# A hybrid transformer block on eight cores: key stacks written in place, one lane's transposes between two scores, and forty transposes of an identity ahead of the second attention

## The chip, the cores and the metric

The kernel runs on the eight cores of one Trainium2 chip. Every core works on two of the sixteen sequences, with no traffic between cores. The metric is the device time of the slowest core in microseconds (us); the median of the runs is compared.

## The reference

`x` is 16 sequences of 512 tokens of width 128, all in f32. Four stages, each added to its input after a layer norm (`ln`):

```python
x = x + attn_a(ln(x))     # 16 heads of 64, causal; itself returns x + out @ Wo
x = x + ffn(ln(x))        # 8 experts, top 2 by a softmax gate, all experts computed
x = x + attn_b(ln(x))     # 16 heads of 8, no mask
x = x + ffn(ln(x))        # the same weights again

def attn_b(x):            # hd = 8
    q, k, v = x @ Wq.T + bq, x @ Wk.T + bk, x @ Wv.T + bv      # split into 16 heads
    scores = einsum('bqhd,bkhd->bhqk', q, k) * hd ** -0.5
    scores = scores * exp(-alpha * abs(i - j))                  # i, j: places of query and key
    return einsum('bhqk,bkhd->bqhd', softmax(scores), v).reshape(B, T, 128) @ Wo.T + bo
```

The change touches the second attention (`attn_b`) and what stands directly around it.

## The kernel before

**Lanes and slots.** The two sequences of a core are two lanes, 0 and 1. All five engines walk through the same list of slots (`run`, a loop written out by hand); in each slot an engine issues its part for lane 0 and then for lane 1, and lane 1 is `OFFSET = 4` slots behind. A lane goes through a head, the units of attention A, a tail (projection and experts), the head of attention B (12 slots), its units, and a second tail. A unit is one score tile: 128 queries of one head against 512 keys; attention B has `UNITS = 64` a lane. Every engine's queue is in order, and the engines meet by semaphores.

**A unit of attention B.** In slot n:
- TensorE (PE) multiplies the queries by the keys of one head into one of three PSUM banks, which the scores of both lanes take in turn (`scores_b`, L1315).
- VectorE (DVE) multiplies the scores by the decay, writes them to one of four buffers in SBUF and takes the row maximum (`tensor_tensor_reduce`, L969), one slot later. This frees the bank.
- POOL subtracts from the maximum (L454).
- Three slots after the score (`LAG`), PE transposes the tile in sixteen blocks of 64x64 (`turn_b`, L1330) into one of two double banks, both lanes in one.
- ScalarE (ACT) takes the exponential of the transposed tile (L624).
- After eight units of a lane PE multiplies them with the values in 32 matmuls (`values_by_probs_b`, L1277). This comes every eighth slot for a lane, so every fourth for both. After sixteen units (four heads, a quad) PE turns the result (`turn_quad`, four 128x128 transposes, L1285) and VectorE normalises it (L948, L951); the other lane's next value product waits for that.

On PE, `both_b` orders a slot: the scores of lanes 0 and 1, the transposes of lanes 0 and 1, then the value product or quad turn. The wait of a score is in `scores_b`, with `at` the slot of the unit:

```python
before = at - 2 + l
if 0 <= before - OFFSET * (1 - l) < UNITS:
    pe.wait_ge(decayed[1 - l], scored_before(1 - l, before + 1))
```

So lane 0's score of a slot waits until VectorE has read lane 1's unit of two slots before, and lane 1's score until lane 0's unit of the slot before has been read.

**Stacks and pads.** A head has 8 features only. Queries and keys are each split into a high and a low part, and the products of parts are stacked along the partitions: four repeats of 8 rows are 32 rows a head, 128 rows a quad. SyncE (SP) copies them from `qk_parts` to `q_stack` and `k_stack`, which share the tile `parts`, with eight DMAs of 64 KB a quad and lane (`stack`, L384): each writes 16 adjacent partitions, 2 rows of 2 KB each. The stacks of quads 0 are issued when VectorE has split queries and keys (`halves_ready`). A score uses 64 of the 128 rows, which hold two heads, so the rows of the other head must be zero on the key side: POOL makes two padded copies `k_pad` of the key stack for each quad (`pad_keys`, L435, a multiplication by a 0/1 column), and the score waits for `k_padded`. The first pads stand in the last two slots of the head, the later ones behind the shifts of slots 10 and 12 of the quad before. A lane's four slots on one half of the rows are the other lane's four slots on the other half.

**Ahead of it.** In the head of attention B, PE transposes the input (L1071), computes queries and keys (L1139) and values (`value_b`, L1144). Then nothing is left for PE until the first stack has landed. In `run`, POOL's part of slot 69 is lane 0's `tail_a` slot 1 (nothing in it now) ahead of lane 1's last normalise of attention A (L445), which PE's last transposes of attention A (L1220) wait for. The two tails after attention A keep `k_pad` idle; in attention A it holds the split keys (`k_hi`, `k_lo`).

Of the kernel before, what the change touches and what calls it, by code (L numbers as in the profile page):

```python
# [19 lines left out]
P = 128  # L20
TILES = SEQ // P
# [64 lines left out]
HEAD_SLOTS = [8, PAD_FIRST_AT + 2]  # L86
UNIT_SLOTS = [UNITS + LAG[A] + 1, UNITS + LAG[B] + 1]
# [14 lines left out]
def unit_b(n):  # L102

    quad, half, head, tile = n // (2 * GROUP), n // GROUP % 2, n // 2 % QUAD, n % 2
    return quad, head, 2 * half + tile


def hybrid_kernel(nc, x, wq_t, wk_t, wv, wo, bwq_t, bbq, bwk_t, bbk, bwv_t, bbv, bwo_t, bbo, alpha,
# [5 lines left out]
    with ctx:  # L114
        def sb(name, shape, dt=f32):
            return ctx.enter_context(nc.sbuf_tensor(name, shape, dt))
# [19 lines left out]
        decay = sb("decay", [P, DIAGONALS * P])  # L136
        head_rows, pair_rows = sb("head_rows", [P, QUAD]), sb("pair_rows", [P, 2])
        order = sb("order", [P, TILES, EXPERTS])
# [44 lines left out]
        q_stack, k_stack = [t[:, 0:QUADS, :] for t in parts], [t[:, QUADS:QUADS + 2, :] for t in parts]  # L183
        k_pad = sbs("k_pad", [P, K_SLOTS, SEQ], f32r)
        k_hi, k_lo = [t[:, 0:2, :] for t in k_pad], [t[:, 2:4, :] for t in k_pad]
# [56 lines left out]
        qkb_psum, qkb_plain, qkb_hi, halves_ready = sems("qkb_psum"), sems("qkb_plain"), sems("qkb_hi"), sems("halves_ready")  # L242
        stacked, k_padded = [[sem(f"stacked{l}{g}") for g in range(QUADS)] for l in LANES], sems("k_padded")
        values_zeroed, values_padded = sems("values_zeroed"), sems("values_padded")
# [99 lines left out]
        def _(sp):  # L344
# [9 lines left out]
            sp.dma_start(decay[:, :], c_lag).then_inc(l_const, 16)  # L354
            sp.dma_start(head_rows[:, :], c_head).then_inc(l_const, 16)
            sp.dma_start(order[:, :, :], c_order).then_inc(l_const, 16)
# [14 lines left out]
            def stack(l, g):  # L371

                if g == 0:

                    sp.wait_ge(halves_ready[l], 2)
                if g >= 2:

                    sp.wait_ge(k_padded[l], 2 * (g - 1))
                k_place = QUADS + g % 2
# [21 lines left out]
        def _(pool):  # L401
# [22 lines left out]

            def pad_keys(l, g, which):

                if (g, which) == (0, 0):
                    pool.wait_ge(alpha_ready, 2)
                pool.wait_ge(stacked[l][g], 2 * REPS * 16)
                pad = 2 * g + which  # L430
                if pad >= K_SLOTS:

                    pool.wait_ge(sb_done[l], 2 * GROUP * (g - 2) + 2 * GROUP)
                hold(pool, pool_passed)
                nc.gpsimd.tensor_scalar(k_pad[l][:, pad % K_SLOTS, :], k_stack[l][:, g % 2, :].bitcast(f32), pair_rows[:, which:which + 1], 1.0,  # L435
                                        ALU.mult, ALU.mult).then_inc(k_padded[l], 1)

# [37 lines left out]

            def tail_a(l, k):
                if k == NORM_AT[A] + 1:
                    inverse_deviation(l, A, 1)

            def head_b(l, k):  # L480
                if k == 1:
                    inverse_deviation(l, B, 0)
                    pad_values(l)
                if k == 5:
                    second_input(l)
                if k >= PAD_FIRST_AT:
                    pad_keys(l, 0, k - PAD_FIRST_AT)

            def full_step_b(l, n):
                step_b(l, n)  # L490

                for which, at in enumerate(PAD_AT):
                    if n >= at and (n - at) % (2 * GROUP) == 0 and (n - at) // (2 * GROUP) + 1 < QUADS:
                        pad_keys(l, (n - at) // (2 * GROUP) + 1, which)

# [7 lines left out]

            run(head_a, step_a, tail_a, head_b, full_step_b, tail_b)

# [215 lines left out]
        def _(dve):  # L721
# [14 lines left out]
            def prepare_b():  # L736

                dve.wait_ge(l_const, 16 * 4)
                nc.vector.tensor_scalar(neg_alpha[:, :], neg_alpha[:, :], -1.0, None, ALU.mult).then_inc(alpha_ready, 1)
                nc.vector.tensor_tensor(pair_rows[:, :], head_rows[:, 0:2], head_rows[:, 2:4], ALU.add).then_inc(alpha_ready, 1)  # L740
                dve.wait_ge(l_attn_b, 16 * 8)
                nc.vector.tensor_scalar(bq_bias[:, :], bq_bias[:, :], HD ** -0.5, None, ALU.mult).then_inc(bias_ready, 1)
# [306 lines left out]
        def _(pe):  # L1049
# [91 lines left out]
            def value_b(l):  # L1141
# [121 lines left out]
            def values_by_probs_b(l, r):  # L1263

                pe.wait_ge(ptb_ready[l], GROUP * (r + 1))
                g, half = r // 2, r % 2

                if r % 2 == l:
                    if l == 0 and r == 0:
                        pe.wait_ge(vb_ready[1], 1)  # L1270
                    else:
                        pe.wait_ge(hb_ready[1 - l], (r + l) // 2)
                else:
                    pe.wait_ge(ob_ready[1 - l], r + l)
                for j in range(TILES):
                    for hh in range(QUAD):
                        mm = nc.tensor.matmul(shared_bank[ROW * hh:ROW * hh + ROW, HALF * half:HALF * half + HALF], v_b[l][:, j, QUAD * g + hh:QUAD * g + hh + 2, :].rearrange("p h c -> p (h c)"),  # L1277
                                              probs_tb[l][:, (QUAD * r + hh) % PT_SLOTS_B, j, :], start=(j == 0), stop=(j == TILES - 1))
                mm.then_inc(pvb_done[l], 1)
# [8 lines left out]
            def scores_b(units):  # L1288

                for l, n in units:  # L1290
# [180 lines left out]
```

## Time and profile before

| | |
|---|---|
| median of 3 runs | 413.79 us (413.62 to 429.32) |
| the profiled execution: its own time | 414.68 us |
| its span, first to last instruction, slowest core (6) | 412.8 us |
| spans of the eight cores | 409.1 to 412.8 us |
| busy PE, ACT, DVE, POOL | 343.0, 262.9, 248.1, 184.1 us |
| mean granted TensorE clock of the cores | 0.946 to 0.958 |
| second attention: first score to last value product | about 245 to 372 us |

Busy is the time in which an engine has an instruction running. A busy PE is not a PE at its peak, as matmuls are pipelined and overlap. The granted clock is given as a share of TensorE's 2.4 GHz: 0.50 is 1.2 GHz. In the timeline a row "x16" merges sixteen instructions of one form, and its duration goes from the first start to the last end; what stands in brackets is the idle time of the engine before it and what ended it.

### The profile page before, as it was taken

The page shows a single profiled execution, that of the slowest core. Times are in us where ns is not written, and L with a number is a line of the kernel's source. Part 1 is how long each engine was busy: PE and PEld are TensorE (multiplying, and loading weights), DVE is VectorE, ACT ScalarE, POOL GpSimd, SP SyncE. Part 2 cuts the span into 40 slices and gives each one's busy share as a digit, 9 for nine tenths or more (in the row PEclk, how much of TensorE's full clock was granted, in tenths as well). Part 3 has the DMA queues.
Part 4 walks back from the last instruction along what each step waited for, and adds up shares of the span by engine and source line. Part 5 has one row for each costly group of instructions (what it writes and reads, how often), then busy time and mean ns, then how long its engine had stood idle before and what let it go on. Part 6 is the DMA issues. An engine that isn't in the chain of part 4 may idle for free. (4 is left out here: it accounts for less than half of the span.)

```text
span 412.8 us, 10761 instructions; the slowest of 8 cores (409.1 to 412.8 us)
## 1 busy us (share of the span) xinstructions
PE 343.0 (83%) x3700; PEld 257.1 (62%) x3700; DVE 248.1 (60%) x998; ACT 262.9 (64%) x700; POOL 184.1 (45%) x299
## 2 busy tenths in 40 slices
PE   1498898899889988999999826978878788787996
PEld 1365665666566656668989514656656666665885
DVE  2675655655565554531587836677777777735584
ACT  1358998999999999871166303566565665662364
POOL 1614444434444444440101518887897896740000
PEclk9996999999999999999999975599999999998699
DMA  7710000000000000000000066551000000000001
GB/s 176 208 41 2 2 1 2 2 2 2 1 2 2 4 2 2 0 3 2 2 0 2 0 97 102 97 91 30 2 2 2 2 4 2 2 2 2 1 2 51
DMA packets 11510, 9.80 MB, mean 24 GB/s; under 512 B 2848, under 2 KB 8896, under 8 KB 11456
## 3 DMA queue, kind: packets, MB, share of 16 engines
q1 hardware_dynamic: 10112, 8.25, 9.9%
q10 hardware_dynamic: 1344, 0.85, 0.8%
q8 instruction: 30, 0.49, 0.5%
q14 instruction: 24, 0.20, 0.1%
HBM read 4.38 MB, written 0.52 MB: 12 GB/s over the span
## 5 line engine op out<-in xcount | busy, mean ns | idle before, releaser
L445 POOL TENSOR_SCALAR units<-units,inverse_sum 128x128 f32<-128x128 f32 (+3 forms) x128 | 66.4, 532 | 98.2 <-DVE inverse_sum L881 98.0
L624 ACT ACTIVATE probs_t<-R 128x512 f32<-128x512 f32 x128 | 69.8, 596 | 58.9 <-PE R L1330 56.5
L454 POOL TENSOR_SCALAR units<-units,max_b 128x512 f32<-128x512 f32 x128 | 87.4, 695 | 25.8 <-DVE max_b L969 22.6
L892 DVE CUSTOM_DVE_ANT_0 units<-R,causal 128x128 f32<-128x128 f32 (+3 forms) x128 | 57.9, 485 | 61.9 <-issue 29.7
L584 ACT ACTIVATE units<-units,neg_max 128x128 f32<-128x128 f32 (+3 forms) x128 | 72.6, 574 | 5.4 <-DVE neg_max L892 5.3
L969 DVE CUSTOM_DVE_ANT_0 units<-R,decay 128x512 f32<-128x512 f32 x86 | 57.6, 688 | 24.1 <-issue 17.5
L1315 PE MATMUL R<-k_pad,parts 64*128 64x512 f32 x86 | 35.8, 536 | 20.5 <-DVE max_b L969 12.7
L571 ACT ACTIVATE probs_t<-R 128x128 f32<-128x128 f32 (+3 forms) x128 | 49.4, 444 | 5.0 <-PE R L1220 4.9
L1330 PEld LDWEIGHTS R<-ident,units 64*128 64x128 f32 x1024 | 47.4, 148 | 5.8 <-issue 2.0
L1201 PE MATMUL R<-k_pad,parts 64*128 64x384 f32 (+3 forms) x384 | 49.2, 351 | 0.6 <-ACT probs_t L571 0.5
L1330 PE MATMUL R<-ident,units 64*128 64x64 f32 x1024 | 47.9, 233 | 0.4 <-POOL units L454 0.2
L1220 PE MATMUL R<-ident,units 64*128 64x64 f32 x640 | 34.1, 228 | 12.6 <-DVE neg_max L892 10.0
L1220 PEld LDWEIGHTS R<-ident,units 64*128 64x128 f32 x640 | 28.8, 140 | 21.6 <-issue 14.9
L1173 PE MATMUL O<-probs_t,tokens 128*64 128x512 f32 (+3 forms) x256 | 38.0, 438 | 1.6 <-issue 1.6
L1201 PEld LDWEIGHTS R<-k_pad,parts 64*128 64x128 f32 x384 | 31.4, 190 | 11.5 <-issue 7.3
L969 DVE CUSTOM_DVE_ANT_0 units<-O,decay 128x512 f32<-128x512 f32 x42 | 28.9, 688 | 14.3 <-issue 14.3
L411 POOL TENSOR_TENSOR rstd<-var_eps,minus_half 128x4 f32<-128x4 f32 x8 | 8.2, 1026 | 62.4 <-DVE var_eps L774 62.4
L1277 PE MATMUL O<-probs_t,heads_a 128*32 128x256 f32 x512 | 31.3, 385 | 1.1 <-DVE tokens L951 0.8
L1315 PEld LDWEIGHTS R<-k_pad,parts 64*128 64x128 f32 x86 | 13.8, 201 | 28.9 <-issue 25.9
L1173 PEld LDWEIGHTS O<-probs_t,tokens 128*64 128x64 f32 x256 | 17.8, 136 | 19.7 <-issue 15.6
L1315 PE MATMUL O<-k_pad,parts 64*128 64x512 f32 x42 | 22.4, 534 | 7.6 <-DVE max_b L969 5.7
L584 ACT ACTIVATION_READ_ACCUMULATOR units<-units,neg_max 128x1 f32 x128 | 27.0, 211 | 0.0
(145 smaller groups left out, 594.1 us busy)
## 6 DMA issues: line engine op xcount, KB each, us to landing
parts<-heads_a SPq DMA_DIRECT2D x64, 64.0 KB, 2.4
heads_a<-in SPq DMA_DIRECT2D x2, 512.0 KB, 11.0
tokens<-in SPq DMA_DIRECT2D x2, 256.0 KB, 5.8
probs_t<-in ACTq DMA_DIRECT2D x2, 256.0 KB, 7.2
probs_t<-in SPq DMA_DIRECT2D x2, 256.0 KB, 9.4
wo_sb<-in SPq DMA_DIRECT2D x1, 512.0 KB, 13.4
out<-tokens SPq DMA_DIRECT2D x4, 128.0 KB, 1.9
decay<-in SPq DMA_DIRECT2D x1, 448.0 KB, 6.2
```

Of the source, the lines that this page charges most:

```text
L445: nc.gpsimd.tensor_scalar(probs_a[l][:, m % P_SLOTS[A], 0:cols], probs_a[l][:, m % P_SLOTS[A], 0:cols], inverse_sum[l][:, m:m + 1], 1.0, A ...
L454: nc.gpsimd.tensor_scalar(logits_b[l][:, m % P_SLOTS[B], :], logits_b[l][:, m % P_SLOTS[B], :], -1.0, max_b[l][:, m:m + 1], ALU.mult, ALU. ...
L571: nc.scalar.activation(probs_t[l][:, h % PT_SLOTS_A, 0:i + 1, P * i:P * i + P].rearrange("p j (a c) -> p a j c", a=2), turned_halves(l, A, ...
L584: nc.scalar.activation(probs_a[l][:, e % P_SLOTS[A], 0:cols], probs_a[l][:, e % P_SLOTS[A], 0:cols], ACT.Exp, scale=-1.0, bias=neg_max[l][ ...
L624: nc.scalar.activation(probs_tb[l][:, t // 2 % PT_SLOTS_B, :, P * (i % 2):P * (i % 2) + P].rearrange("p j (a c) -> p a j c", a=2), turned_ ...
L892: nc.vector.tensor_tensor_reduce(out=probs_a[l][:, n % P_SLOTS[A], 0:cols], in0=scores_bank(l, n)[:, 0:cols], in1=causal[:, SEQ - cols:SEQ ...
L969: nc.vector.tensor_tensor_reduce(out=logits_b[l][:, e % P_SLOTS[B], :], in0=single_bank(l, e), in1=decay[:, first:first + SEQ], scale=1.0, ...
L1173: mm = nc.tensor.matmul(O[l][DK * hh:DK * hh + DK, P * j:SEQ], v_a[l][:, j, DK * (h % V_HEADS):DK * (h % V_HEADS) + DK], probs_t[l][:, h % ...
L1201: mm = nc.tensor.matmul(scores_bank(l, n)[:, 0:cols], q[rows, slot, queries], k[rows, slot, 0:cols], start=(which == 0), stop=(which == 2))
L1220: mm = nc.tensor.transpose(to[:, half, HALF_P * j:HALF_P * j + HALF_P], of[rows, P * j:P * j + P], ident[rows, rows])
L1315: nc.tensor.matmul(single_bank(l, n), q_stack[l][rows, g, P * i:P * i + P], k_pad[l][rows, (2 * g + hh % 2) % K_SLOTS, :], start=True, sto ...
L1330: mm = nc.tensor.transpose(to[:, half, HALF_P * j:HALF_P * j + HALF_P], of[rows, P * j:P * j + P], ident[rows, rows])
```

## The change

- **Stacks written in place.** The rows of a quad are interleaved: a DMA now writes every eighth partition from 2r + pair on (16 rows), so that the lower 64 partitions hold the first head of each pair and the upper 64 the second. The key rows go straight into the padded key tile, slot 2 (g mod 2) + pair, whose other rows stay zero. `k_pad` becomes a part of the tile `parts`. POOL's pads (`pad_keys`), their mask (`pair_rows`, `head_rows` and its DMA) and the waits for them are gone. POOL zeroes `k_pad` once a lane (`zero_keys`), in slot 1 of `tail_a`. A stack of quad 2 or 3 waits for the scores of the quad two before it, and the order of the stacks on SP changes.
- **Head order.** Heads of a quad are taken in the order 0, 2, 1, 3, so a lane again keeps one half of the rows for four slots.
- **Order in a slot.** `both_b` issues lane 0's score, the transposes of both lanes, lane 1's score, then the rest.
- **Forty transposes** of the identity by itself on PE, after lane 1's `value_b`, into a bank that nothing reads before it is overwritten.

```diff
-PAD_FIRST_AT = 10
-PAD_AT = [10, 12]
+HEAD_ORDER = [0, 2, 1, 3]
+CLOCK_TURNS = 40
-STACK_AT = [0, 5, 7, 23]
+STACK_AT = [0, 5, 16, 32]
...
-        parts = sbs("parts", [P, QUADS + 2, SEQ], f32r)
+        parts = sbs("parts", [P, QUADS + 2 + K_SLOTS, SEQ], f32r)
-        k_pad = sbs("k_pad", [P, K_SLOTS, SEQ], f32r)
+        q_stack, k_pad = [t[:, 0:QUADS, :] for t in parts], [t[:, QUADS + 2:, :] for t in parts]
...
             def stack(l, g):
                 if g == 0:
                     sp.wait_ge(halves_ready[l], 2)
+                    sp.wait_ge(keys_zeroed[l], 1)
                 if g >= 2:
-                    sp.wait_ge(k_padded[l], 2 * (g - 1))
+                    sp.wait_ge(sb_done[l], 2 * GROUP * (g - 1))
-                for two in range(2):
-                    feats = slice(ROW * g + 2 * HD * two, ROW * g + 2 * HD * two + 2 * HD)
-                    for r in range(REPS):
-                        first, q_half, k_half = HALF_P * two + 2 * HD * r, r // 2, 2 + r % 2
-                        sp.dma_start(parts[l][first:first + 2 * HD, g:k_place + 1:k_place - g, :].bitcast(f32),
+                for r in range(REPS):
+                    for pair in range(2):
+                        first, k_place, q_half, k_half = 2 * r + pair, QUADS + 2 + 2 * (g % 2) + pair, r // 2, 2 + r % 2
+                        feats = slice(ROW * g + 2 * HD * pair, ROW * g + 2 * HD * pair + 2 * HD)
+                        sp.dma_start(parts[l][first:P:HD, g:k_place + 1:k_place - g, :].bitcast(f32),
                                      qk_parts[l][feats, q_half:k_half + 1:k_half - q_half, :]).then_inc(stacked[l][g], 16)
...
-            def pad_keys(l, g, which):
...
+            def zero_keys(l):
+                pool.wait_ge(sa_done[l], UNITS)
+                nc.gpsimd.memset(k_pad[l].bitcast(f32), 0.0).then_inc(keys_zeroed[l], 1)
...
             def tail_a(l, k):
+                if k == 1:
+                    zero_keys(l)
...
+            def keep_clock():
+                for k in range(CLOCK_TURNS):
+                    nc.tensor.transpose(duo[2][:, 0, P * (k % TILES):P * (k % TILES) + P], ident[:, :], ident[:, :])
...
-                    if n % (2 * GROUP) in (0, 2):
-                        pe.wait_ge(k_padded[l], 2 * g + hh + 1)
...
-                    rows = slice(HALF_P * (hh // 2), HALF_P * (hh // 2) + HALF_P)
-                    nc.tensor.matmul(single_bank(l, n), q_stack[l][rows, g, P * i:P * i + P], k_pad[l][rows, (2 * g + hh % 2) % K_SLOTS, :],
+                    rows = slice(HALF_P * (hh % 2), HALF_P * (hh % 2) + HALF_P)
+                    nc.tensor.matmul(single_bank(l, n), q_stack[l][rows, g, P * i:P * i + P], k_pad[l][rows, 2 * (g % 2) + hh // 2, :],
                                      start=True, stop=True).then_inc(sb_done[l], 1)
...
             def both_b(n):
-                scores_b([(l, n[l]) for l in LANES if n[l] < UNITS])
+                scores_b([(0, n[0])] if n[0] < UNITS else [])
                 turn_lanes_b(dict(enumerate(n)), n[0])
+                scores_b([(1, n[1])] if n[1] < UNITS else [])
                 for l in LANES:
                     rest_b(l, n[l])
...
                 if k == 7:
                     value_b(l)
+                    if l == LANES[-1]:
+                        keep_clock()
```

## Rows read from the trace of the kernel before

**Rows 1.** Windows: stretch, sum, busy PE PEld DVE ACT POOL, granted clock, DMA share, GB/s.

```profile
180.00:200.00 20.00, 19.95 (x172) 15.81 (x169) 4.56 (x21) 5.35 (x14) 2.77 (x4) 1.00 0.00 1
255.00:260.00 5.00, 4.58 (x52) 3.84 (x54) 3.58 (x11) 2.38 (x5) 3.96 (x6) 0.50 0.64 107
...
242.00:243.00 1.00, 0.00 (x0) 0.00 (x0) 0.00 (x0) 0.00 (x0) 0.00 (x0) 0.74 0.61 100
266.00:267.00 1.00, 1.00 (x20) 0.56 (x16) 0.31 (x2) 0.90 (x2) 1.00 (x3) 0.81 0.61 105
```

**Rows 2.** Timeline, one slot: start, duration, engine, line, operation, count, [idle before, releaser].

```profile
283.93 0.47 PE L1315 MATMUL O<-k_pad,parts 64*128 64x512 f32 x1 [0.52 <-DVE max_b L969]
...
284.24 0.68 PE L1330 MATMUL R<-ident,units 64*128 64x64 f32 x16
...
284.57 0.69 DVE L969 CUSTOM_DVE_ANT_0 units<-O,decay 128x512 f32<-128x512 f32 x1 [0.18 <-issue]
...
285.19 0.69 DVE L969 CUSTOM_DVE_ANT_0 units<-R,decay 128x512 f32<-128x512 f32 x1
...
285.42 0.47 PE L1315 MATMUL R<-k_pad,parts 64*128 64x512 f32 x1 [0.50 <-DVE max_b L969]
```

**Rows 3.** Timeline of PE, four slots from value product to value product.

```profile
302.90 1.93 PE L1277 MATMUL O<-probs_t,heads_a 128*32 128x256 f32 x32
...
309.27 0.50 PE L1315 MATMUL R<-k_pad,parts 64*128 64x512 f32 x2 [0.49 <-DVE max_b L969]
...
310.19 1.93 PE L1277 MATMUL O<-probs_t,heads_a 128*32 128x256 f32 x32
...
312.06 0.49 PE L1315 MATMUL O<-k_pad,parts 64*128 64x512 f32 x1
```

**Rows 4.** Timeline, first slots with both lanes, at the low clock.

```profile
249.78 0.76 PE L1315 MATMUL O<-k_pad,parts 64*128 64x512 f32 x1 [1.80 <-POOL k_pad L435]
...
264.06 0.80 PE L1315 MATMUL R<-k_pad,parts 64*128 64x512 f32 x2
...
265.64 2.27 PE L1277 MATMUL O<-probs_t,heads_a 128*32 128x256 f32 x32
...
267.84 0.49 PE L1315 MATMUL O<-k_pad,parts 64*128 64x512 f32 x1
```

**Rows 5.** Timeline of PE, slots in which only lane 1 has scores.

```profile
363.98 0.49 PE L1315 MATMUL O<-k_pad,parts 64*128 64x512 f32 x1
...
363.98 0.98 PE L1330 MATMUL R<-ident,units 64*128 64x64 f32 x18
...
364.77 0.47 PE L1315 MATMUL R<-k_pad,parts 64*128 64x512 f32 x1
...
365.56 0.48 PE L1315 MATMUL R<-k_pad,parts 64*128 64x512 f32 x1
```

**Rows 6.** Timeline, PE's last work ahead of the second attention.

```profile
236.46 1.05 PE L1144 MATMUL O<-bv_sb,probs_t 128*128 128x128 f32 x8
```

**Rows 7.** Timeline, the turn of a quad.

```profile
286.34 0.65 PE L1285 MATMUL O<-ident,probs_t 128*128 128x128 f32 x4
```

**Rows 8.** Timeline of stacks and first pads; last line: the DMAs of line 384.

```profile
236.60 11.57 SPq L384 DMA_DIRECT2D parts<-heads_a  x18
...
243.75 1.36 POOL L435 TENSOR_SCALAR k_pad<-parts,pair_rows 128x512 fp32r<-128x512 f32 x2 [8.79 <-DMA parts<-heads_a]
...
248.85 0.69 POOL L435 TENSOR_SCALAR k_pad<-parts,pair_rows 128x512 fp32r<-128x512 f32 x1 [0.40 <-DVE max_b L969]
...
DMA to landing us min/median/max: 2.3/2.4/3.8
```

**Rows 9.** Timeline, POOL's last normalise of attention A, its waiter, and a memset.

```profile
184.70 0.69 POOL L445 TENSOR_SCALAR units<-units,inverse_sum 128x512 f32<-128x512 f32 x1 [0.38 <-DVE inverse_sum L881]
...
185.44 0.33 PEld L1220 LDWEIGHTS R<-ident,units 64*128 64x128 f32 x8 [0.18 <-POOL units L445]
...
226.46 1.00 POOL L459 MEMSET heads_a<- 128x1088 f32 x1
```

More of the change, by code:

```diff
@@ L79 @@
 PRODUCT_AT = [0, 0, 1, 2, 3, 3, 4, SCALE_GAP + 1]
-PAD_FIRST_AT = 10
-PAD_AT = [10, 12]
+HEAD_ORDER = [0, 2, 1, 3]
+CLOCK_TURNS = 40
 GROUP_AT, KEEP_AT, TURN_AT, NORMALISE_AT = 1, 3, 4, 5
-STACK_AT = [0, 5, 7, 23]
+STACK_AT = [0, 5, 16, 32]
 HALF_P = P // 2
-HEAD_SLOTS = [8, PAD_FIRST_AT + 2]
+HEAD_SLOTS = [8, 12]
 UNIT_SLOTS = [UNITS + LAG[A] + 1, UNITS + LAG[B] + 1]
@@ L102, in unit_b @@
 def unit_b(n):
-    quad, half, head, tile = n // (2 * GROUP), n // GROUP % 2, n // 2 % QUAD, n % 2
+    quad, half, head, tile = n // (2 * GROUP), n // GROUP % 2, HEAD_ORDER[n // 2 % QUAD], n % 2
     return quad, head, 2 * half + tile
@@ L136, in hybrid_kernel @@
         decay = sb("decay", [P, DIAGONALS * P])
-        head_rows, pair_rows = sb("head_rows", [P, QUAD]), sb("pair_rows", [P, 2])
         order = sb("order", [P, TILES, EXPERTS])
@@ L178, in hybrid_kernel @@
         probs_a, logits_b = units, units
-        parts = sbs("parts", [P, QUADS + 2, SEQ], f32r)
+        parts = sbs("parts", [P, QUADS + 2 + K_SLOTS, SEQ], f32r)
         q_hi, q_lo = [t[:, 0:2, :] for t in parts], [t[:, 2:4, :] for t in parts]
         x_hi, x_lo = [t[:, 4, :] for t in parts], [t[:, 5, :] for t in parts]
-        q_stack, k_stack = [t[:, 0:QUADS, :] for t in parts], [t[:, QUADS:QUADS + 2, :] for t in parts]
-        k_pad = sbs("k_pad", [P, K_SLOTS, SEQ], f32r)
+        q_stack, k_pad = [t[:, 0:QUADS, :] for t in parts], [t[:, QUADS + 2:, :] for t in parts]
         k_hi, k_lo = [t[:, 0:2, :] for t in k_pad], [t[:, 2:4, :] for t in k_pad]
@@ L242, in hybrid_kernel @@
         qkb_psum, qkb_plain, qkb_hi, halves_ready = sems("qkb_psum"), sems("qkb_plain"), sems("qkb_hi"), sems("halves_ready")
-        stacked, k_padded = [[sem(f"stacked{l}{g}") for g in range(QUADS)] for l in LANES], sems("k_padded")
+        stacked, keys_zeroed = [[sem(f"stacked{l}{g}") for g in range(QUADS)] for l in LANES], sems("keys_zeroed")
         values_zeroed, values_padded = sems("values_zeroed"), sems("values_padded")
@@ L354, in _ @@
             sp.dma_start(decay[:, :], c_lag).then_inc(l_const, 16)
-            sp.dma_start(head_rows[:, :], c_head).then_inc(l_const, 16)
             sp.dma_start(order[:, :, :], c_order).then_inc(l_const, 16)
@@ L423, in second_input @@
                                         ALU.add).then_inc(bo_added[l], 1)
-            def pad_keys(l, g, which):
[L427 to L436, printed above, removed]
+            def zero_keys(l):
+                pool.wait_ge(sa_done[l], UNITS)
+                nc.gpsimd.memset(k_pad[l].bitcast(f32), 0.0).then_inc(keys_zeroed[l], 1)
             def step_a(l, n):
@@ L485, in head_b @@
                     second_input(l)
[L486 to L494, printed above, removed]
             def tail_b(l, k):
@@ L502, in round_weights @@
                 nc.gpsimd.tensor_scalar(hi[:, :], raw, 1.0, 1.0, ALU.mult, ALU.mult).then_inc(weights_hi, 1)
-            run(head_a, step_a, tail_a, head_b, full_step_b, tail_b)
+            run(head_a, step_a, tail_a, head_b, step_b, tail_b)
         @block.scalar
@@ L736, in prepare_b @@
             def prepare_b():
-                dve.wait_ge(l_const, 16 * 4)
+                dve.wait_ge(l_const, 16 * 3)
                 nc.vector.tensor_scalar(neg_alpha[:, :], neg_alpha[:, :], -1.0, None, ALU.mult).then_inc(alpha_ready, 1)
-                nc.vector.tensor_tensor(pair_rows[:, :], head_rows[:, 0:2], head_rows[:, 2:4], ALU.add).then_inc(alpha_ready, 1)
                 dve.wait_ge(l_attn_b, 16 * 8)
@@ L1277, in values_by_probs_b @@
                         mm = nc.tensor.matmul(shared_bank[ROW * hh:ROW * hh + ROW, HALF * half:HALF * half + HALF], v_b[l][:, j, QUAD * g + hh:QUAD * g + hh + 2, :].rearrange("p h c -> p (h c)"),
-                                              probs_tb[l][:, (QUAD * r + hh) % PT_SLOTS_B, j, :], start=(j == 0), stop=(j == TILES - 1))
+                                              probs_tb[l][:, (QUAD * r + HEAD_ORDER.index(hh)) % PT_SLOTS_B, j, :], start=(j == 0), stop=(j == TILES - 1))
                 mm.then_inc(pvb_done[l], 1)
@@ L1311, in scores_b @@
                         pe.wait_ge(decayed[l], n - len(single_banks) + 1)
-                for l, n in units:
-                    g, hh, i = unit_b(n)
-                    rows = slice(HALF_P * (hh // 2), HALF_P * (hh // 2) + HALF_P)
-                    nc.tensor.matmul(single_bank(l, n), q_stack[l][rows, g, P * i:P * i + P], k_pad[l][rows, (2 * g + hh % 2) % K_SLOTS, :],
+                    rows = slice(HALF_P * (hh % 2), HALF_P * (hh % 2) + HALF_P)
+                    nc.tensor.matmul(single_bank(l, n), q_stack[l][rows, g, P * i:P * i + P], k_pad[l][rows, 2 * (g % 2) + hh // 2, :],
                                      start=True, stop=True).then_inc(sb_done[l], 1)
```

1 line of the change is left out of this document (removed).

## The prediction

> **What bounds the kernel now.** I read the page first (busy times, the forty slices), then the windows, then the timeline of the second attention, where all parts of the change but one lie. Before it, from 180 to 200 us, TensorE has no gap: 19.95 of 20 us [rows 1]. There a stall on PE is paid in full.
>
> In the second attention no engine is full. Look at one slot, in which both lanes' score matmuls go out together [rows 2]: scores at 283.93, sixteen transposes from 284.24, VectorE on lane 0 at 284.57 and, 0.62 later, on lane 1 at 285.19; the next scores at 285.42, after 0.50 us in which PE waited for VectorE. Score to VectorE is 0.64, VectorE to score 0.85, so the loop is 1.49 us. It is the chain bank, score, VectorE, bank: three banks take the scores of the two lanes in turn, so each score needs the score three places ahead of it to be read. As PE's queue is in order, and the pair stands ahead of the transposes, the later of the two waits holds all sixteen transposes back.
>
> Every fourth slot has a product with the values (V below) [rows 3]: scores at 309.27, V at 310.19, next scores at 312.06. So V follows its scores by 0.92 and takes 1.87, and such a slot (2.79) is full on PE. From V to V are 7.29 us for four slots (302.90 to 310.19). From slot 13 (267.84 [rows 4]) to lane 1's last score in slot 67 (365.56 [rows 5]) are 54 slots in 97.7 us, 7.24 per four.
>
> **The clock.** PE ends its last work ahead of the second attention at 237.51 and stands still; in 242 to 243 the granted clock falls to the 1.2 GHz level (mean 0.74) and comes back to 2.4 GHz only in 266 to 267 [rows 1, 6], during the first V (265.64 [rows 4]). Between, PE was busy 4.58 of 5 us (255 to 260) at 0.50 [rows 1]. Slots 4 to 12 run there: from 249.78 to 264.06 eight slots of 1.785, V 1.58 after its scores, and the V slot 3.78 [rows 4].
>
> **The change, part by part.**
>
> *Scores with the transposes between.* Call lane 0's score of a slot S0, lane 1's S1. PE now issues S0, transposes, S1, then the rest. S1 waits for lane 0's unit of the slot before, S0 for lane 1's unit two slots back. What does S0 with its sixteen transposes take? Where the scores of lane 0 have run out, exactly this pattern stands in the trace: 363.98, 364.77, 365.56, so 0.79 each, transposes starting beside the score [rows 5]. Where S0 had to wait I take the 0.92 of the slot above [rows 3]. S1 to V: between 0 and the 0.31 from scores to transposes [rows 2], I take 0.16. S1 and the next S0 use opposite halves of the array, as the pair did, and go together. Follow four slots a (with V), b, c, d, from S0a = 0 after a wait:
> a: S1 0.92, V 1.08 to 2.94; VectorE on lane 1 from 1.56.
> b: S0 2.94, S1 3.73; VectorE 3.58 and 4.37.
> c: S0 3.73, S1 4.52; VectorE, now without a gap (0.62 apart), 4.99 and 5.61.
> d: S0 waits for VectorE's 4.37 + 0.85 = 5.22; S1 6.14; VectorE 6.23 and 6.85.
> next a: S0 waits for 5.61 + 0.85 = 6.46.
> Four slots take 6.46 where they took 7.24. Over 54 slots, 13.5 x 0.78 = 10.5 us less. Against it: a turn of four heads (0.65 us [rows 7]) follows S1d; it was hidden in PE's idle 0.50. Now 6.46 - 6.14 = 0.32 hide it, 0.33 are left, and there are six inside the loop (three a lane): 2.0 us. Together -8.5. Were every S0 and transposes 0.92, the same table gives 6.64 and a quad costs 0.68: -4; were all 0.79, 6.33: -10.
>
> *The first, slow slots.* At 1.2 GHz the loop is 1.785 and S0 to S1 at most 1.58. A slot takes half of their sum, 1.68 (d above: two scores must fit between a score and the one that frees its bank): eight slots 13.5 for 14.3, -0.8; the V slot +0.2 for S1.
>
> *No pads.* POOL's sixteen pads go. In the loop POOL has room, and I count nothing there. At the start they stood in the path: lane 1's stack has landed by 248.85, where its pad starts, and slot 4's scores start at 249.78 [rows 4, 8]: -0.9. Lane 0's start (pad at 243.75) moves as much, but slot 4 waits for lane 1. The stack's own time stays: sixteen DMAs at a pitch of 0.64 (18 issues in 11.57 us) and 2.4 to landing [rows 8] make 236.60 + 15 x 0.64 + 2.4 = 248.6. SP's issue sets the pitch; number and bytes stay, rows now lie eight partitions apart. Bounds for that: from nothing to a doubled pitch (a rival below). The new stack order puts both lanes' second quads ahead of the third ones, which wait for sixteen scores and are needed sixteen slots later, over 20 us for the 8 x 0.64 + 2.4 that they need: nothing. Two constants fewer at the start: nothing.
>
> *Zeroing the key pads.* Two memsets of 2048 columns on POOL. One of 1088 takes 1.00 [rows 9], so 1.9 each. Lane 1's falls where POOL is idle. Lane 0's stands in POOL's order ahead of lane 1's last normalise. POOL is free at 184.32 and starts that normalise at 184.70; PE's last transposes wait for it (185.44) [rows 9]. With the memset it starts at 184.32 + 1.9 = 186.2: PE stands 1.5 us, in the stretch where it has no gap. +1.5 (bounds 0, if another order of arrival lets it slip, and 1.9).
>
> *Forty transposes of the identity.* Eight 128-column products took 1.05 us [rows 6], 0.131 each, so forty take 5.2 and end at 242.8; at half clock 10.5, at 248.0. Lane 1's stack lands at 248.6; lane 0's four lone units before slot 4 hide the first, and the second costs at most about 1. I take 0. What do they buy? The clock held until 242.8 or shortly after. But then only lane 0 works, four scores and eight transposes, until 248.8, as sparse a time as the one before the fall. I expect the clock to fall again, and to be back earlier than now: from slot 4 on PE has almost no gap (1.58 of 1.68), where it had 0.42 in 5 us. If it returns in the middle of the eight slots, four of them cost 1.17 (three warm slots in 6.46 - 2.94) for 1.68, and the V slot half of its 1.0: -2.5. Bounds: 0 (as now) and -5.1 (held throughout: 8 x 0.51 + 1.0).
>
> A rule speaks against this part. In the Trainium skill, page "TensorE: Matmul & The Clock Gate", section Part 4: PE-mode transpose, it is said that the full clock does not engage for transposes, since they do not count as busy PE in the same way. By that rule the forty bring nothing; the sum with the clock as before is -8.5, and with the clock held it would be -13.6. The trace agrees in so far as a stretch rich in transposes stayed at 0.50 [rows 1].
>
> **Sum.** +1.5 - 0.9 - 0.8 + 0.2 - 2.5 - 8.5 = -11.0 on the profiled execution's 414.68 us (span 412.8): 403.7. The median of the runs shown, 413.79, lies 0.9 lower: **402.8**.
>
> **Rivals.**
> 1. *The clock returns no earlier*, with the first V: 402.8 + 2.5 = 405.3. For it: busy 4.58 of 5 us did not bring it back. Against: the new slots leave still less idle. 25%.
> 2. *The clock is held throughout*: 402.8 - 2.6 = 400.2. Against: about 6 us with little on PE. 13%.
> 3. *The new order brings little*, because another wait takes the loop's place (POOL's shift, ScalarE's banks, a later V): four slots stay near 7.24, 402.8 + 8.5 + 0.8 = 412, or between. For it: V slots were already full on PE. Against: a loop of 1.49 is crossed three times in two slots now, and PE shows 0.50 idle in each slot without V. 16%.
> 4. *Slower than before*: rows eight partitions apart make each stack DMA dearer at SP. Sixteen issues precede slot 4, so x us more on each cost 16x; from x = 0.69, a pitch of 1.33, all is eaten up, and at three times the pitch (1.92) the time is 402.8 + 20.5 = 423. For it: nothing in the trace has this pattern. Against: same rows, same bytes. 4%.
>
> **How the numbers follow.** Forecast 42%, rivals 25, 13, 16 and 4. The range from 398.5 (rival 2 with the -10 of the loop) to 411 leaves out rival 4, about half of rival 3 and some of the low end, some 2 in 10. Within 2% is about what a measurement of this kernel can tell from no change; the bound is 405.5. Below it lie most of the forecast (0.34), nearly all of rival 2 (0.12) and under half of rival 1 (0.11): faster 0.57. Slower by over 2% (422) is rival 4 beyond three times the pitch and mishaps: 0.03. The rest, 0.40, is the same.
>
> **What would show it.** V to V near 6.5 instead of 7.29; VectorE two units back to back across slots b to d; single S0, then transposes, then S1 and S0 together. Slot 4's scores at the landing of lane 1's stack, less than 0.3 after it. POOL's memset ahead of its last normalise near 184 and PE idle some 1.5 us behind it. Forty transposes ending 5 us after the value products, and the clock low for part of 245 to 262. I am wrong if V to V stays above 7, if the stacks' pitch is not 0.64, or if the clock never falls.

## Result and profile after

The changed kernel takes **399.04 us** (median of four executions, 398.40 to 399.41). The kernel before, executed once more beside it, took 416.25 us (its four: 413.62, 413.79, 416.25 and 429.32); the ratio is **0.9612 [0.9593, 0.9631]**: faster by 3.9%. Ratios, and the medians from here on, leave out the few executions that took over 1.5% longer than the fastest of their kernel, as the 429.32 did. Forecast were 402.8 us, a range of 398.5 to 411, and 0.57 for faster by over 2%.

The profile's page, the lines on the engines:

```profile
span 397.0 us, 10751 instructions; the slowest of 8 cores (391.8 to 397.0 us)
...
PE 347.6 (88%) x3740; PEld 258.7 (65%) x3740; DVE 245.1 (62%) x997; ACT 259.8 (65%) x700; POOL 176.3 (44%) x285
...
PEclk9999899999999999999999999599999999998699
```

PE is busy for 4.6 us more (343.0 before), about what the forty transposes take, in a span 15.8 us shorter: the time came out of waits. The windows that answer to [rows 1], on core 2, the slowest:

```profile
180.00:200.00 20.00, 18.61 (x164) 15.02 (x160) 4.50 (x21) 4.60 (x11) 5.77 (x5) 1.00 0.00 1
247.00:248.00 1.00, 0.69 (x7) 0.28 (x5) 1.00 (x3) 0.60 (x1) 0.90 (x2) 0.59 0.64 100
255.00:260.00 5.00, 4.93 (x79) 4.41 (x77) 4.69 (x17) 4.27 (x9) 4.84 (x8) 0.76 0.50 83
257.00:258.00 1.00, 1.00 (x19) 0.85 (x16) 0.93 (x5) 1.00 (x2) 1.00 (x2) 0.79 0.61 105
```

From 180 to 200 us PE now stands for 1.39 us. The granted clock falls in 247 to 248 (242 to 243 before) and is back in 257 to 258 (266 to 267 before). Now the loop, from one value product (L1262) to the next; score matmuls are L1295 (timeline of PE, to set against [rows 2, 3]):

```profile
293.27 1.93 PE L1262 MATMUL O<-probs_t,heads_a 128*32 128x256 f32 x32
295.13 0.49 PE L1295 MATMUL R<-parts 64*128 64x512 f32 x1
295.14 0.86 PE L1310 MATMUL R<-ident,units 64*128 64x64 f32 x14
295.82 0.47 PE L1295 MATMUL R<-parts 64*128 64x512 f32 x1
295.84 0.28 PE L1310 MATMUL R<-ident,units 64*128 64x64 f32 x2
295.93 0.47 PE L1295 MATMUL O<-parts 64*128 64x512 f32 x1
...
299.60 1.93 PE L1262 MATMUL O<-probs_t,heads_a 128*32 128x256 f32 x32
...
304.68 0.66 PE L1270 MATMUL O<-ident,probs_t 128*128 128x128 f32 x4
...
306.36 1.93 PE L1262 MATMUL O<-probs_t,heads_a 128*32 128x256 f32 x32
...
313.53 1.72 PE L1262 MATMUL O<-probs_t,heads_a 128*32 128x256 f32 x28 [0.40 <-DVE tokens L931]
```

From V (the value product) to V are 6.33 us without the turn of a quad (L1270), 6.76 with one turn, and 7.17 with the next, where V also waits 0.40 us for VectorE's normalise of the other lane (L931). Before they were 7.29, 7.41 and 7.66. Scores now stand alone, the transposes beside and between them, and up to 306.36 no row of PE has a wait in brackets. VectorE's units (L949) in the same stretch:

```profile
296.47 0.69 DVE L949 CUSTOM_DVE_ANT_0 units<-R,decay 128x512 f32<-128x512 f32 x1
...
297.08 0.69 DVE L949 CUSTOM_DVE_ANT_0 units<-O,decay 128x512 f32<-128x512 f32 x1
...
298.31 0.69 DVE L949 CUSTOM_DVE_ANT_0 units<-R,decay 128x512 f32<-128x512 f32 x1
```

They follow one another by 0.61 to 0.62 us (the one at 297.70 is left out), without a gap, as the forecast had it for slots b to d. The start of the second attention, PE, against [rows 4, 6], and SP's issues of the stacks, against [rows 8]; L1130 are the forty transposes:

```profile
237.04 1.05 PE L1124 MATMUL O<-bv_sb,probs_t 128*128 128x128 f32 x8
237.93 4.53 PE L1130 MATMUL R<-ident 128*128 128x128 f32 x40
244.34 0.46 PE L1295 MATMUL R<-parts 64*128 64x512 f32 x1 [1.88 <-DMA parts<-heads_a]
244.64 0.39 PE L1295 MATMUL O<-parts 64*128 64x512 f32 x1
244.87 0.39 PE L1295 MATMUL R<-parts 64*128 64x512 f32 x1
...
246.94 0.59 PE L1295 MATMUL O<-parts 64*128 64x512 f32 x1
...
249.45 0.80 PE L1295 MATMUL R<-parts 64*128 64x512 f32 x2 [0.92 <-DMA parts<-heads_a]
...
259.28 0.49 PE L1295 MATMUL R<-parts 64*128 64x512 f32 x1
...
260.32 1.93 PE L1262 MATMUL O<-probs_t,heads_a 128*32 128x256 f32 x32
262.19 0.49 PE L1295 MATMUL O<-parts 64*128 64x512 f32 x1
```

```profile
237.18 15.38 SPq L381 DMA_DIRECT2D parts<-heads_a  x24
```

Lane 0's score of slot 4 goes out at 246.94; the x2 at 249.45 are lane 1's of slot 4 and lane 0's of slot 5. And POOL and PE at the end of the first attention, against [rows 9]:

```profile
183.52 1.81 POOL L424 MEMSET parts<- 128x2048 f32 x1
...
185.30 0.69 POOL L433 TENSOR_SCALAR units<-units,inverse_sum 128x512 f32<-128x512 f32 x1
...
186.04 0.46 PE L1205 MATMUL R<-ident,units 64*128 64x64 f32 x8 [1.39 <-POOL units L433]
```

**Where the 15.8 us are**, between the slowest cores (6 before, 2 after), from the starts of marked instructions; "slot 4" is lane 1's first score. In the rows but the first and the last the eight cores say the same:

| stretch | before | after | gain |
|---|---|---|---|
| start to last score of attention A | 182.0 | 181.2 | 0.8 (cores lie between 180.0 and 182.0 in either kernel) |
| from there to the first Wo projection | 3.88 | 5.23 | -1.35 |
| to slot 4 | 63.9 | 63.0 | 0.9 |
| slot 4 to slot 13 | 18.06 | 12.74 | 5.3 |
| slot 13 to the last score | 97.72 | 88.49 | 9.2 |
| last score to the end | 47.3 | 46.3 | 1.0 |

### The profile page after: what moved, and what is told of

It is laid out like the page before. It is cut to its first block, busy times and chain, and to the rows that moved or that the text cites. A ratio compares the mean times of both kernels' runs of the same rounds, so it can differ in the third digit from the quotient of the medians.

```text
span 397.0 us, 10751 instructions; the slowest of 8 cores (391.8 to 397.0 us)
## 1 busy us (share of the span) xinstructions
PE 347.6 (88%) x3740; PEld 258.7 (65%) x3740; DVE 245.1 (62%) x997; ACT 259.8 (65%) x700; POOL 176.3 (44%) x285
## 4 chain that ended last, share of the span: by engine, by line
PE 67%; issue 10%; DVE 9%; ACT 5%; DMA 4%; SPq 3%; POOL 1%; DVEq 0%; ACTq 0%; POOLq 0%
PE R L1310 8%; PE O L1262 7%; PE O L1158 7%; PE R L1186 6%; PE R L1205 5%; PE O L1043 5%; PE R L1295 4%; PE O L1044 3%; PE O L1045 3%; DMA heads_a<-in 3%; PE R L1244 3%; PE R L1043 3%; SPq L381 2%; PE O L1083 2%; PE R L1044 2%
## 5 line engine op out<-in xcount | busy, mean ns | idle before, releaser
L605 ACT ACTIVATE probs_t<-R 128x512 f32<-128x512 f32 x128 | 68.6, 614 | 45.3 <-PE R L1310 45.1
L949 DVE CUSTOM_DVE_ANT_0 units<-R,decay 128x512 f32<-128x512 f32 x86 | 56.6, 687 | 17.9 <-issue 12.4
L1310 PE MATMUL R<-ident,units 64*128 64x64 f32 x1024 | 56.7, 232 | 1.3 <-POOL units L442 0.7
L1310 PEld LDWEIGHTS R<-ident,units 64*128 64x128 f32 x1024 | 49.3, 144 | 5.5 <-issue 2.1
L1186 PE MATMUL R<-parts 64*128 64x384 f32 (+3 forms) x384 | 49.2, 351 | 0.6 <-ACT probs_t L552 0.5
L1205 PE MATMUL R<-ident,units 64*128 64x64 f32 x640 | 33.9, 228 | 14.0 <-DVE neg_max L872 10.0
L1295 PE MATMUL R<-parts 64*128 64x512 f32 x86 | 40.9, 508 | 4.6 <-DMA parts<-heads_a 2.8
L1205 PEld LDWEIGHTS R<-ident,units 64*128 64x128 f32 x640 | 28.9, 140 | 22.9 <-issue 14.8
L1186 PEld LDWEIGHTS R<-parts 64*128 64x128 f32 x384 | 31.4, 190 | 11.3 <-issue 7.6
L949 DVE CUSTOM_DVE_ANT_0 units<-O,decay 128x512 f32<-128x512 f32 x42 | 28.8, 687 | 8.6 <-issue 8.6
L1262 PE MATMUL O<-probs_t,heads_a 128*32 128x256 f32 x512 | 30.9, 382 | 1.2 <-DVE tokens L931 1.2
L1158 PEld LDWEIGHTS O<-probs_t,tokens 128*64 128x64 f32 x256 | 17.8, 136 | 19.7 <-issue 15.9
L1295 PEld LDWEIGHTS R<-parts 64*128 64x128 f32 x86 | 16.6, 199 | 14.3 <-DVE max_b L949 7.2
L1262 PEld LDWEIGHTS O<-probs_t,heads_a 128*32 128x32 f32 x512 | 15.6, 109 | 12.6 <-issue 3.6
```

The source lines that it names most:

```text
L605: nc.scalar.activation(probs_tb[l][:, t // 2 % PT_SLOTS_B, :, P * (i % 2):P * (i % 2) + P].rearrange("p j (a c) -> p a j c", a=2), turned_ ...
L949: nc.vector.tensor_tensor_reduce(out=logits_b[l][:, e % P_SLOTS[B], :], in0=single_bank(l, e), in1=decay[:, first:first + SEQ], scale=1.0, ...
L1158: mm = nc.tensor.matmul(O[l][DK * hh:DK * hh + DK, P * j:SEQ], v_a[l][:, j, DK * (h % V_HEADS):DK * (h % V_HEADS) + DK], probs_t[l][:, h % ...
L1186: mm = nc.tensor.matmul(scores_bank(l, n)[:, 0:cols], q[rows, slot, queries], k[rows, slot, 0:cols], start=(which == 0), stop=(which == 2))
L1205: mm = nc.tensor.transpose(to[:, half, HALF_P * j:HALF_P * j + HALF_P], of[rows, P * j:P * j + P], ident[rows, rows])
L1310: mm = nc.tensor.transpose(to[:, half, HALF_P * j:HALF_P * j + HALF_P], of[rows, P * j:P * j + P], ident[rows, rows])
```

## Experiments

Ratios are to the kernel before, run on the same chip beside it. "Start" is first score to first V, "loop" first V to last score, "tail" last score to end. Before: start 19.9 to 21.0, loop 99.5 to 100.8, tail 44.9 to 47.3. After: 15.4 to 16.0, 90.3 to 90.4, 42.5 to 46.3.

**The order of a slot alone.** The kernel before, with only this:

```diff
 def both_b(n):
-    scores_b([(l, n[l]) for l in LANES if n[l] < UNITS])
+    scores_b([(0, n[0])] if n[0] < UNITS else [])
     turn_lanes_b(dict(enumerate(n)), n[0])
+    scores_b([(1, n[1])] if n[1] < UNITS else [])
```

> The kernel before with one edit: lane 0's score, the transposes, then lane 1's score. Pads, stacks and the start stay. Theory 1 (the order gives most: the shorter loop in the slots at 2.4 GHz, and fuller slots at 1.2 GHz that bring the clock back before the first value product): four slots fall from 7.29 to 6.3 to 6.5 us, first value product some 4 us earlier against the first pair, time 13 to 15 us below before, ratio 0.964 to 0.969. Theory 2 (the clock's early return is owed to the forty transposes): four slots as above, but the clock low from about 242 to 266 as before; time 9 to 10 us below, ratio 0.976 to 0.979.

400.45 us, 0.9655 [0.9627, 0.9684]; start 16.2 to 16.4, loop 90.8 to 91.0. This edit gives nearly everything. The clock was low for 13.7 us and back before the first V, so its early return needs no transposes of the identity.

**The old order in the changed kernel.** The same two lines of `both_b` set back:

> The changed kernel with the old order in a slot: both scores, then the transposes. Theory 1: four slots back to 7.25 to 7.3 us, the clock back only with the first value product, 13 to 15 us slower than the changed kernel, so within 1.5 us of the kernel before, ratio 0.995 to 1.001. Theory 2 (pads and forty transposes carry part of the gain of their own): 9 to 11 us slower than the changed kernel, ratio 0.984 to 0.989.

404.56 us, 0.9736 [0.9686, 0.9785]; start 16.3 to 16.8, loop 92.8. The gain had been expected to go; most of it stayed. So another edit carries it too. It is in `scores_b`, and the diff shown ahead of the prediction left it out: two loops became one.

```diff
 def scores_b(units):
     for l, n in units:
         ... (the waits of the unit)
-    for l, n in units:
-        g, hh, i = unit_b(n)
         ... (the matmul of the unit)
```

With two loops both lanes' waits stand ahead of both matmuls; with one, each wait stands ahead of its own. (The order alone separates them too, as it calls `scores_b` once a lane.) Two runs test it.

**Old order and two loops in the changed kernel:**

> The changed kernel with the true old order: both scores' waits ahead of both scores, then the scores, then the transposes. (The run with the old order alone kept the changed kernel's waits, each directly ahead of its own score.) Theory 1 (the loop of 1.49 us lives on the joint wait, which holds both scores and the transposes for the later bank): first value product to last score back to 98 to 100 us from 90.3, first score to first value product 18 to 21 from 15.7, 12 to 14 us slower than the changed kernel, ratio 0.991 to 0.997. Theory 2 (the pads on POOL made the old slots long): the loop stays near 92.8 us as with the separate waits, ratio 0.972 to 0.977.

414.76 us, 1.0016 [1.0001, 1.003]; start 19.6 to 21.0, loop 99.9 to 101.4. The whole gain is gone, and what is left of the change (stacks in place, zeroing, head order, forty transposes) sums to nothing here. Its slots at 1.2 GHz, PE:

```profile
252.76 0.76 PE L1297 MATMUL R<-parts 64*128 64x512 f32 x1 [0.56 <-DVE max_b L949]
...
254.54 0.79 PE L1297 MATMUL R<-parts 64*128 64x512 f32 x2 [0.57 <-DVE max_b L949]
...
256.33 0.76 PE L1297 MATMUL O<-parts 64*128 64x512 f32 x1 [0.57 <-DVE max_b L949]
```

The pitch is 1.785 again, as in [rows 4], with a pair in every slot and a wait ahead of it.

**Only the two lines deleted, in the kernel before:**

> The kernel before with one edit: each score's wait directly ahead of that score; order, pads and start stay. Theory 1 (joint wait): first value product to last score falls from 99.8 to 92.5 to 93.5 us, first score to first value product from 20.9 to 16.5 to 17.5, time 10 to 12 us below before, ratio 0.972 to 0.977. Theory 2 (pads): the slots stay at 1.49, within 2 us of before, ratio 0.995 to 1.003.

401.56 us, 0.9691 [0.9643, 0.9738]; start 16.3 to 16.7, loop 92.8. PE:

```profile
289.70 1.93 PE L1277 MATMUL O<-probs_t,heads_a 128*32 128x256 f32 x32
...
292.37 0.48 PE L1313 MATMUL R<-k_pad,parts 64*128 64x512 f32 x1
293.00 0.50 PE L1313 MATMUL R<-k_pad,parts 64*128 64x512 f32 x1
...
293.67 0.48 PE L1313 MATMUL O<-k_pad,parts 64*128 64x512 f32 x1
...
294.22 0.50 PE L1313 MATMUL R<-k_pad,parts 64*128 64x512 f32 x1
...
296.36 1.93 PE L1277 MATMUL O<-probs_t,heads_a 128*32 128x256 f32 x32
```

V to V is 6.66. The scores have come apart by themselves: lane 0's goes out when its own bank is read, some 0.6 us ahead of lane 1's, and VectorE has work meanwhile. Two deleted lines are worth some 7 of the loop's 9 to 10 us; the transposes between the scores add 2.4 (92.8 to 90.4).

**Heads in order.** `HEAD_ORDER = [0, 1, 2, 3]`, all else as changed; the two scores of a slot then use the same half of the array:

> The changed kernel with the heads of a quad in the order 0, 1, 2, 3, so that a lane changes the half of the rows every two slots instead of every four, and a lane-1 score and the lane-0 score behind it lie on the same half in every second slot. If it matters that the two go together: PE loses up to 0.2 us in such slots and the loop from first value product to last score grows from 90.3 to 93 to 96 us. If VectorE sets the pace of these slots anyway, as in the table of the prediction: 90.2 to 91.2 us, time within 0.8 us of the changed kernel, ratio 0.960 to 0.964.

401.49 us, 0.969 [0.9672, 0.9708]; start 16.1 to 16.6, loop 92.8, V to V 6.49. PE:

```profile
292.10 0.49 PE L1295 MATMUL O<-parts 64*128 64x512 f32 x1 [0.27 <-DVE max_b L949]
...
294.60 1.93 PE L1262 MATMUL O<-probs_t,heads_a 128*32 128x256 f32 x32
...
298.66 0.49 PE L1295 MATMUL R<-parts 64*128 64x512 f32 x1 [0.26 <-DVE max_b L949]
...
301.09 1.28 PE L1262 MATMUL O<-probs_t,heads_a 128*32 128x256 f32 x19
```

PE waits for VectorE again in one slot of four. The wait is for lane 1's unit of the slot behind V, which VectorE starts 0.77 after the score's start (290.58 to 291.35) where the changed kernel has 0.65 (295.82 to 296.47); why it is later is not shown. Neither theory was hit: 92.8 lies just under the range of the first and well above that of the second. The loss is 2.5 us, as much as the transposes between give. Whether this head order would cost as much without the transposes between was not run.

**No forty transposes.** `CLOCK_TURNS = 0`:

> The changed kernel without the forty transposes. Theory 1 (they hold the clock only until the sparse start, in which it falls anyway, and what brings it back are the fuller slots): the clock falls about 5 us earlier, near 242, and returns at the same place, 254 to 258; the time stays within 0.7 us of the changed kernel, ratio to before 0.960 to 0.963. Theory 2 (they shorten the slow stretch): the clock returns later, with the first value product, time 2 to 4 us above the changed kernel, ratio 0.966 to 0.971.

398.72 us, 0.9618 [0.9591, 0.9645]; start 15.5 to 15.9. The clock fell some 4 us earlier (mean of the cores; 1 to 7) and was low for 13.7 us instead of 10.2, at no cost.

**The clock held at the start.** 54 transposes, and more behind lane 0's scores 2, 3 and 4, into the bank that the slot's transposes overwrite later:

```diff
-CLOCK_TURNS = 40
+CLOCK_TURNS = 54
+START_FILL, LAST_FILL = [0, 0, 10, 8], 12
...
+def fill(n, count):
+    for j in range(count):
+        nc.tensor.transpose(duo[1 + n % 2][:, 0, P * (j % TILES):P * (j % TILES) + P], ident[:, :], ident[:, :])
```

> The changed kernel with 54 instead of 40 transposes ahead of the second attention and 30 more behind lane 0's scores 2, 3 and 4, where TensorE waits for lane 1's stack. Theory 1 (they count as work, and the fall at 244 to 248 comes of the sparse stretch behind the forty): the clock is held through to slot 5 on most cores, first score to first value product 14.3 to 15.2 instead of 15.7 us, time 0.5 to 1.2 us below the changed kernel, ratio 0.957 to 0.960. Theory 2 (they do not count): the clock falls as before, 15.6 to 16.2 us, ratio 0.960 to 0.963.

399.15 us, 0.964 [0.9615, 0.9666]. Windows 242 to 260, the changed kernel's core 2 first:

```profile
242.00:260.00 18.00, 13.94 (x154) 10.77 (x152) 12.81 (x40) 7.55 (x14) 11.95 (x18) 0.72 0.60 98
```

Then this kernel's core 2:

```profile
242.00:260.00 18.00, 16.77 (x207) 12.38 (x209) 14.03 (x44) 8.86 (x16) 12.72 (x19) 1.00 0.55 91
```

The clock is held, on all eight cores (0.72 to 0.81 in the changed kernel), and the start is still 15.7 to 15.9: slot 4 to the first V is 9.8 instead of 10.9 on core 2 (10.6 in the mean of the cores), and slot 4 comes 1.0 later behind the filler. From slot 6 on a slot takes 1.22 us, and VectorE's units follow each other by 0.61 without a gap (249.80 to 259.58 on core 2): with the clock held, VectorE sets the pace there.

**Zeroing one slot later.** In POOL's `tail_a`, behind lane 1's last normalise:

```diff
-if k == 1:
+if k == 2:
     zero_keys(l)
```

> The changed kernel, lane 0's zeroing one slot later on POOL, so that it stands behind lane 1's last normalise of the first attention. Theory 1 (the 1.39 us that TensorE stands before its last eight transposes there are paid in full, as this stretch has no gap): the memset no longer delays that normalise, and the time falls by 1.2 to 1.5 us, ratio to before 0.957 to 0.959. Rival (the stall is taken up again before the second attention starts, where the engines wait for each other): within 0.4 us of the changed kernel, ratio 0.960 to 0.962.

397.6 us, 0.9592 [0.9561, 0.9623]. Last score of attention A to first Wo projection is 3.88 again on all cores, and PE is busy for 19.95 of 20 us from 180 to 200. The total is 1.4 us lower, as the stage asks, but the intervals of the two kernels overlap, and in the profiled execution tails of 46 us came on five cores instead of two: the stage shows the gain, the total alone would not.

**Filler in the tail.** Sixteen transposes of the identity in `tail_b`, k = 2, behind lane 1's last turn, where PE stood:

```diff
+if l == LANES[-1]:
+    for j in range(16):
+        nc.tensor.transpose(duo[2][:, 1, P * (j % TILES):P * (j % TILES) + P], ident[:, :], ident[:, :])
```

> The changed kernel with sixteen more transposes of the identity in the second tail, after lane 1's last quad turn, where TensorE stands 2.1 us for VectorE and the clock falls on some cores for 3.4 or 10.2 us. Theory 1 (transposes count as work for the clock, as before the second attention, where it stayed up while they ran): the clock stays at 2.4 GHz on all or nearly all cores there, last score to end 42.5 to 43.5 us on every core instead of 42.6 to 46.3, time 2.5 to 4 us below the changed kernel, ratio to before 0.950 to 0.956. Theory 2 (a transpose does not count as busy TensorE): the clock falls as often as without them, time within 0.7 us, ratio 0.959 to 0.963.

396.09 us, 0.9564 [0.9545, 0.9584]; tails 42.5 to 43.9. Windows of the changed kernel, a core with a tail of 42.6 and the slowest, with 46.3:

```profile
core 0: us, PE busy (x) PEld busy (x) DVE busy (x) ACT busy (x) POOL busy (x), PEclk, DMA share, GB/s
...
365.00:370.00 5.00, 5.00 (x25) 3.94 (x25) 3.88 (x20) 3.09 (x6) 1.01 (x1) 1.00 0.01 2
...
core 2: us, PE busy (x) PEld busy (x) DVE busy (x) ACT busy (x) POOL busy (x), PEclk, DMA share, GB/s
360.00:365.00 5.00, 3.27 (x16) 2.68 (x16) 3.17 (x17) 1.19 (x2) 1.02 (x1) 0.82 0.00 0
365.00:370.00 5.00, 5.00 (x20) 4.46 (x20) 4.10 (x22) 0.60 (x1) 1.01 (x1) 0.50 0.01 2
```

With the filler, core 2:

```profile
360.00:365.00 5.00, 3.86 (x28) 3.07 (x27) 3.49 (x17) 1.20 (x2) 0.79 (x1) 1.00 0.00 0
365.00:370.00 5.00, 5.00 (x25) 3.98 (x25) 3.88 (x21) 3.09 (x6) 1.01 (x1) 1.00 0.00 2
```

No core now has the long fall (10.2 us); five have none, three one of 3.4 us.

**Zeroing late and filler in the tail, together:**

> The changed kernel with two edits that were run one by one: lane 0's zeroing one slot later, and the sixteen transposes in the second tail. If each of the two pays where the stages showed it (1.34 us ahead of lane 1's last transposes of the first attention; last score to end 42.5 to 43.9 us on every core), the time falls 3.8 to 4.6 us below the changed kernel, to 394.5 to 395.3, ratio to before 0.952 to 0.955. If the slowest core finds another clock fall at the end, the first edit is lost in it: ratio 0.956 to 0.958.

**394.98 us, 0.954 [0.9517, 0.9562]**, the lowest median here, within the expected range; tails 42.5 to 43.9. Its interval overlaps that of the filler alone.

**And the start filled too** (54 transposes, then 6, 5, 6):

> As the run before, and 54 transposes ahead of the second attention with 17 behind lane 0's scores 2, 3 and 4 (30 held the clock, but put slot 4 off by about 0.9 us, which is what the clock gave back). If 17 still hold the clock and delay slot 4 by less than 0.4 us: first score to first value product 15.0 to 15.4 instead of 15.7 us, time 0.3 to 0.7 us below the run with two edits. If the clock falls: the same time within 0.4 us.

395.68 us, 0.9558 [0.9525, 0.9591]: no better. This smaller filler held the clock on two cores only.

## Why the prediction came out as it did

**The sum.** The two profiled executions are 15.8 us apart where 11.0 was forecast. The slow slots give 2.2 of the difference; the tail (1.0) and the time to the last score of attention A (0.8, which lies within the cores' spread) had no term; the order gives 0.7. 399.0 lies inside the range, near its low end, and that is partly luck: the low end was worked out for a clock held throughout and a loop of -10, and neither came.

**The order, forecast -8.5, measured -9.2.** What failed is the attribution. The prediction gave it all to the transposes that stand between the scores. The runs give some 7 us to the two waits coming apart, which the diff does in `scores_b` as well as in `both_b`, and 2.4 to the place of the transposes. The sentence that the later of the two waits holds everything back was right; that the order was needed to undo it was not.

The steady table is good: 6.46 forecast without a turn and 6.33 measured. That is also the figure of its lower bound, but not by the bound's way. Lane 0's score to lane 1's took 0.67 to 0.75, not 0.79; the next score of lane 0 followed VectorE's start on the unit that frees its bank by 0.75 instead of 0.85; V followed lane 1's score by 0.40 instead of 0.16; and lane 1's score and lane 0's next went nearly together in one place of three (295.82 and 295.93), else 0.48 and 0.62 apart. At the place with 0.48 the two lie on the same half of the array, which the prediction had not seen. A turn costs 0.43 and, every second time, 0.84, as V then waits for VectorE's normalise; forecast was 0.33 for each. The two bounds beside the table do not come out of its own rules: 0.92 throughout gives 6.6 and about -7 instead of 6.64 and -4, and 0.79 throughout about -11 instead of -10. Of the two, only the -10 entered the range, at its low end.

**The slow slots and the clock, forecast -3.1, measured -5.3.** The clock did come back in the middle of these slots, as forecast. The step that failed is that slot 4 waits for lane 1's stack. That held for the old pair. In the new order only lane 1's score of slot 4 waits; lane 0's goes out 2.5 us ahead of it (246.94), and at 249.45 lane 0's score of slot 5 goes out beside lane 1's of slot 4. So seven slots instead of eight stand between the stack and slot 12: 9.83 us (249.45 to 259.28) for the 11.4 forecast. The V slot took 2.9 for 3.5. The runs bear the step out: lane 0's score of slot 4 follows the first score by 3.05 us where the waits are apart in the kernel before, and by 5.0 to 5.2 in the kernel before itself and with the joint wait in the changed one.

The mean of the seven, 1.40, is near that of the forecast (1.43, from 1.68 and 1.17, half each), but by luck: the five at 1.2 GHz took 1.69, 1.22, 1.62, 1.24 and 1.45, not 1.68 each, and the two around the return of the clock 1.39 and 1.22, not 1.17. Why they differ is not shown. VectorE's units follow each other there by 0.61 to 0.62 even at 1.2 GHz (251.00, 251.62, 252.23), and POOL's shift ran without a gap:

```profile
251.29 10.98 POOL L442 TENSOR_SCALAR units<-units,max_b 128x512 f32<-128x512 f32 x16 [1.49 <-DVE max_b L949]
```

That is 0.69 a unit, 1.37 a slot. With VectorE that near to setting the pace, the clock can give little: holding it throughout took 1.1 us off slots 4 to 12 on core 2 and lost 1.0 ahead of them, where rival 2 had priced it at 2.6. POOL does not set the pace there, as the slots of the held clock took 1.22.

**Pads, forecast -0.9, measured -0.9.** Lane 1's first score starts 12.27 us after the stacks' first issue (237.18 to 249.45), 13.18 before, and 0.25 after its stack has landed (249.20). The pitch at SP did not grow with the interleaved rows (24 issues in 15.38 us, 0.64); rival 4 is out.

**Zeroing, forecast +1.5, measured +1.35**, by the mechanism forecast: the memset, 1.81, stands ahead of the normalise, and PE's 1.39 passes into the stage.

**Forty transposes, forecast 5.2 us at no cost, measured 4.53 at no cost.** They moved the fall of the clock by some 4 us and bought nothing. The rule set against them, of the Trainium skill, page "TensorE: Matmul & The Clock Gate", section Part 4: PE-mode transpose (the full clock does not engage for transposes, as they do not count as busy PE in the same way), gave the right sign here for another reason. The filled start and the filled tail show that transposes of this kind, put where PE stood, keep the clock at 2.4 GHz, so the measurement speaks against the rule. Whether transposes alone would bring the clock up from 1.2 GHz is not shown, nor in which mode PE ran them, as the rows name them MATMUL.

**The tail was not forecast.** In the changed kernel it is 42.5 to 42.7 on the six cores whose clock stays or falls for 3.4 us, and 46.2 to 46.3 on cores 2 and 5, where it falls for 10.2. In the kernel before it is 44.9 to 47.3, with a fall of 3.4 to 10.2 us on every core. The slowest core sets the time, so only 1.0 us of the tail's gain is in the result; the filler brought 3 us more. Why the fall is rarer in the changed kernel is not shown.

**Rivals.** Rival 1 (clock back with the first V) and 2 (held throughout) are out by the clock's rows, rival 3 by V to V. Of rival 3 one wait is seen, the later V at every second turn (0.40).

## What to carry to other kernels

Where one in-order queue serves two interleaved streams, put each wait directly ahead of the instruction that needs it; waits gathered ahead of a pair make the earlier one as late as the later one, here 3% of the kernel. Before work is spent on TensorE's clock, ask which engine sets the pace in that stretch: where VectorE did, full clock brought 1.1 us, and the filler that held it cost 1.0; where PE did, in the tail, sixteen filler transposes brought 3 us. A memset that moves to an idle engine still stands in that engine's queue: look at what is next in it, and who waits for that.

## What the hardware showed that I had not expected

Transposes of an identity, put where TensorE would stand, kept its granted clock at 2.4 GHz: 1.00 from 242 to 260 on all eight cores with filler, 0.72 to 0.81 without. The same instructions can leave the clock up on one core and at 1.2 GHz for 10.2 us on the next: cores 0 and 2 of one execution differ by 3.7 us in the tail. Two score matmuls on opposite halves of the array overlap almost wholly (0.47 each; 295.82 and 295.93, 0.11 apart). On one half they start 0.23 apart at 2.4 GHz (lane 0's at 244.64 and 244.87), so a row's 0.47 is not the time for which a score keeps the next one out.
